# The seam of an adaLN + attention + mixture-of-experts kernel: shared-expert product ahead of the last batch's transposes, and GpSimd's last sends without pauses

## The chip, the cores and the metric

The program runs on one core of one Trainium2 chip. A core has five engines with their own instruction streams: TensorE (PE, matmuls and transposes into PSUM), VectorE (DVE), ScalarE (ACT), GpSimd (POOL) and SyncE (SP, which issues DMAs); they meet at semaphores. The metric is the device time of the program in microseconds (us), lower is better, here the median of a few runs.

## The reference

For x of 8 batches x 1024 tokens x 128 features: two adaptive layer norms, a local attention and a mixture of experts.

```python
mod = (silu(c) @ wmod).reshape(8, 6, 1, 128)          # sa, ca, ga, sb, cb, gb; |ga|, |gb| >= 0.25
h = layernorm(x) * (1 + ca) + sa
w = exp(tanh((h @ W + b) @ h.T / distance)); w[diagonal] = 0; w /= sum(w) + 1e-7
x = x + ga * (w @ h)
h = layernorm(x) * (1 + cb) + sb
top2 = top_k(h @ Wg, 2); combine = softmax(top2 values) at the 2 of 8 experts, else 0
sparse = sum over e of combine[e] * (relu(h @ W1[e] + b1[e]) @ W2[e] + b2[e])
shared = relu(h @ Ws1 + bs1) @ Ws2 + bs2
out = x + gb * (sparse + shared)
```

Hidden width is 512, all in float32.

## The kernel before, in words

The work has three stretches. **Attention** goes batch by batch (8 batches, B = 8); within batch b the router of batch b-1 or b-2 is worked out as well. **The seam** is what lies between the last attention product and the first expert: it finishes the residual and the router of the last batch (number 7), and fills TensorE with the shared expert, which needs no routing, for eight tiles of 512 tokens (n = 0 to 7). **The experts** then go over 47 tiles of sorted rows, and the rest of the shared expert and the output follow.

The order on every engine is written out by hand, one function per engine; nothing is scheduled by a tool. Semaphores are the only link between the engines, and each engine takes its own list strictly in order, so one late semaphore holds all that stands behind it on that engine.

The names that the change and the prediction touch, with the lines of the profile:

- `shared_up(n)` on TensorE: 12 matmuls of 128x512 (three for each of four parts, L1746 to L1748) from the split halves of the tokens into the four banks of `score`. It needs both halves of the tokens of tile n (`split_x`: ACT rounds, L958; DVE takes the remainder, L1285) and the `relu` of tile n-1 (ACT, L968), which empties those banks.
- `shared_down(n)`: 16 matmuls (32 in the trace's count, which has two records for each float32 one), L1954, from `hidden` into one of two banks; it needs `relu(n)`. ACT takes the result out in `evacuate_shared(n)`, L987.
- `transpose_h2(7, half)`: four transposes, L1729, of the normalised rows of batch 7 (`last_xhat`, which lies in `rows_all`). ACT scales and stores them in `stage_h2t` (L849), and `gate_logits(7)` (8 matmuls of 128x8, L1787) makes the router's logits of them.
- On DVE `moments_2(7)` (L1075, L1079) and `normalise_2(7)` (L1169, 8 instructions) make `last_xhat`; between them GpSimd's `rstd_2(7)` (L555, L557) makes the reciprocal standard deviation. `last_rows` (L1431 to L1433) makes the two copies of the rows to be sent and overwrites `last_xhat`, so it waits for the transposes. `choose(7)` (L1219 to L1228) picks two experts, `count_chosen(7)` (L1234 to L1242) counts, TensorE's `ranks(7)` (L1793, L1794) sums over partitions, `take_ranks(7)` (L1252) and `assign(7)` (L1261 to L1277) give each row its place and end in the semaphore `slots_ready`.
- TensorE's `total_ranks` (L1968) gives the final counts; DVE's `total_counts`, `large_tiles`, `small_tiles` and `small_table` (L1489 to L1483) make the tables of tiles.
- GpSimd's `send_next()` is one indirect DMA (L577): 128 rows of 130 floats from SBUF to their places in the table `rows_x` in DRAM. A batch has 16 of them (m = 0 to 7 from the first copy, 8 to 15 from the second). At the seam 36 are left: 4 of batch 5, 16 of batch 6, 16 of batch 7; the first of a batch waits for that batch's `slots_ready`.
- SP's queue at the seam: 8 stores of padding rows (L427, once the counts are there), the first three experts' weights (L401), then a wait until all rows of all batches have landed (L438), and the loads of the first three tiles of rows (L409). TensorE's `transpose_rows(0, 0)` (L2005) is the first instruction that needs such a tile; it stands between `shared_down(6)` and `shared_down(7)`.

Of the kernel before, what the change touches and what calls it, by code (L numbers as in the profile page):

```python
# [35 lines left out]
B, S, D = 8, 1024, 128  # L36
# [74 lines left out]
def adaln_moe(nc, x, c_t, wmod, w_att, b_att, wg, packs, out):  # L111
    with ExitStack() as ctx:
# [376 lines left out]
        def _(pool):  # L489
# [237 lines left out]
            send_next()  # L727
            send_next()
            send_next()
            send_next()  # L730
            send_next()
            send_next()
            send_next()
            send_next()
            send_next()
            rstd_2(B - 1)
            send_next()
            send_next()
            send_next()
            send_next()  # L740
            send_next()
            send_next()
            pool.wait_ge(hidden_ready, 5)
            send_next()
            send_next()
            send_next()
            send_next()
            send_next()
            send_next()
            send_next()  # L750
            send_next()
            send_next()
            send_next()
            pool.wait_ge(hidden_ready, 9)
            send_next()
            send_next()
            send_next()
            send_next()
            pool.wait_ge(hidden_ready, 12)
            send_next()  # L760
            send_next()
            send_next()
            send_next()
            send_next()
            send_next()
            send_next()

# [32 lines left out]
        def _(act):  # L800
# [192 lines left out]
            evacuate_shared(0)  # L993
            stage_h2t(B - 1, 0)
            stage_h2t(B - 1, 1, xt_ps[0])
            split_x(3, 1, shared_rows(3))
            split_x(4, 0, shared_rows(4))
            relu(2, w_shared, 0)
            gap_exponent(B - 1)
            evacuate_shared(1)  # L1000
            relu(3, w_shared, 1)
            split_x(5, 1, shared_rows(5))
            evacuate_shared(2)
            split_x(6, 0, shared_rows(6))
            relu(4, w_shared, 0)
# [64 lines left out]
        def _(dve):  # L1070
# [452 lines left out]
            normalise_2(B - 1, last_xhat)  # L1523
            last_rows()
            route_chain[B - 1] = choose(B - 1)
            count_chosen(B - 1, route_chain[B - 1])
            take_ranks(B - 1)
            split_x(3, 1, shared_rows(3))
            assign(B - 1)
            split_x(4, 0, shared_rows(4))  # L1530
            total_counts()
            large_tiles()
            split_x(5, 1, shared_rows(5))
            small_tiles()
            small_table()
            split_x(6, 0, shared_rows(6))
# [554 lines left out]
```

## Time and profile before

| | us |
|---|---|
| median of 3 runs (lowest, highest) | 650.17 (649.95, 651.16) |
| the profiled execution, its own time | 649.77 |
| its span, first to last instruction | 648.0 |
| TensorE busy | 611.2 (94%) |
| DVE, ACT, POOL busy | 460.6 (71%), 401.9 (62%), 344.2 (53%) |
| mean granted TensorE clock | 0.987 of full speed |

The profile is of one execution. Times in it are counted from the first instruction. "Idle before" in square brackets is time in which the engine stood still before an instruction, with the instruction that released it. The granted clock is 1.00 at 2.4 GHz and 0.50 at 1.2 GHz; a value between is the mean over a slice in which it changed. TensorE is busy in nearly every slice; of the 40 slices of 16.2 us only the first, the last and the nineteenth, from 291.6 to 307.8 us, are under 8 tenths: this nineteenth, at 6 tenths and with a granted clock of 7 tenths, is the seam.

### The profile page before, as it was taken

The page shows a single profiled execution, that of the slowest core. Times are in us where ns is not written, and L with a number is a line of the kernel's source. Part 1 is how long each engine was busy: PE and PEld are TensorE (multiplying, and loading weights), DVE is VectorE, ACT ScalarE, POOL GpSimd, SP SyncE. Part 2 cuts the span into 40 slices and gives each one's busy share as a digit, 9 for nine tenths or more (in the row PEclk, how much of TensorE's full clock was granted, in tenths as well). Part 3 has the DMA queues.
Part 4 walks back from the last instruction along what each step waited for, and adds up shares of the span by engine and source line. Part 5 has one row for each costly group of instructions (what it writes and reads, how often), then busy time and mean ns, then how long its engine had stood idle before and what let it go on. Part 6 is the DMA issues. An engine that isn't in the chain of part 4 may idle for free.

```text
span 648.0 us, 13360 instructions
## 1 busy us (share of the span) xinstructions
PE 611.2 (94%) x4311; PEld 557.7 (86%) x4311; DVE 460.6 (71%) x1403; ACT 401.9 (62%) x643; POOL 344.2 (53%) x341
## 2 busy tenths in 40 slices
PE   3898999999999998986999999999999999999995
PEld 2586988898889897885999999999999999999995
DVE  7889888898989898984632666776545545453788
ACT  3588787878787876554356555565655656555441
POOL 4541614766666666767560566666655556556000
PEclk9999999999999999987999999999999999999999
DMA  7140000111111110111166466556666666611982
GB/s 291 43 163 2 1 1 10 38 33 34 35 34 34 34 39 33 42 43 46 59 206 201 149 176 204 185 177 198 187 214 187 185 196 191 201 33 35 360 306 114
DMA packets 29885, 76.44 MB, mean 118 GB/s; under 512 B 7126, under 2 KB 11374, under 8 KB 29712
## 3 DMA queue, kind: packets, MB, share of 16 engines
q1 hardware_dynamic: 20480, 58.49, 27.8%
q0 software_dynamic: 8640, 16.93, 7.7%
q8 instruction: 23, 0.38, 0.3%
q10 hardware_dynamic: 720, 0.47, 0.2%
q14 instruction: 22, 0.18, 0.1%
HBM read 53.53 MB, written 23.24 MB: 118 GB/s over the span
## 4 chain that ended last, share of the span: by engine, by line
PE 49%; DVE 3%; issue 1%; ACT 0%; ACTq 0%
PE value L1954 24%; PE score L1746 7%; PE score L1748 7%; PE score L1747 7%; PE value L2005 2%; PE misc L1954 1%; PE misc L2005 1%; PE misc L1787 1%; PE value L2044 1%; DVE res L1659 0%; DVE rows_all L1169 0%; ACT work L968 0%; DVE rows_all L1657 0%; DVE rows_all L1658 0%; DVE rows_all L1655 0%
## 5 line engine op out<-in xcount | busy, mean ns | idle before, releaser
L781 POOL DMA_INDIRECT rows_z<-tile_y,tags x138 | 143.1, 1037 | 110.1 <-DVE tile_y L1571 48.6
L1746 PE MATMUL score<-h_hi,h_lo 128*128 128x512 f32 (+1 forms) x252 | 93.8, 372 | 2.1 <-DVE h_hi L1285 1.8
L1774 PE MATMUL value<-w_ring,work 128*128 128x129 f32 x768 | 93.5, 279 | 2.0 <-ACT work L841 1.9
L1774 PEld LDWEIGHTS value<-w_ring,work 128*128 128x128 f32 x768 | 91.1, 195 | 4.3 <-ACT work L841 2.5
L968 ACT ACTIVATE work<-score,w_ring 128x512 f32<-128x512 f32 (+1 forms) x96 | 53.1, 615 | 58.8 <-PE score L1748 57.2
L1748 PE MATMUL score<-h_hi,h_lo 128*128 128x512 f32 (+1 forms) x252 | 88.6, 352 | 0.0
L1747 PE MATMUL score<-h_hi,h_lo 128*128 128x512 f32 (+1 forms) x252 | 88.3, 350 | 0.0
L577 POOL DMA_INDIRECT rows_x<-work,slot x64 | 64.8, 1012 | 39.8 <-issue 15.2
L839 ACT ACTIVATE work<-work 128x1024 f32<-128x1024 f32 x64 | 67.2, 1050 | 26.6 <-DVE work L1182 26.4
L1182 DVE TENSOR_TENSOR work<-score,lw 128x1024 f32<-128x1024 f32 x64 | 76.5, 1214 | 1.8 <-PE score L1748 1.2
L1954 PE MATMUL value<-w_ring,work 128*128 128x128 f32 x640 | 75.4, 275 | 0.0
L1954 PEld LDWEIGHTS value<-w_ring,work 128*128 128x128 f32 x640 | 73.3, 192 | 0.0
L841 ACT ACTIVATE work<-work 128x1024 f32<-128x1024 f32 x64 | 67.8, 1059 | 2.0
L968 ACT ACTIVATE work<-score,rows_all 128x256 f32<-128x256 f32 (+1 forms) x92 | 43.8, 547 | 38.6 <-PE score L1748 37.8
L968 ACT ACTIVATE work<-score,w_shared 128x512 f32<-128x512 f32 x64 | 40.3, 684 | 41.0 <-PE score L1748 39.6
L1746 PE MATMUL score<-q_hi,h_lo 128*128 128x512 f32 x128 | 53.8, 420 | 4.8 <-DVE work L1182 4.3
L1289 DVE TENSOR_TENSOR h_lo<-w_ring,h_lo 128x512 fp32r<-128x512 f32 x24 | 16.6, 693 | 55.8 <-ACT h_lo L961 55.7
L1954 PE MATMUL value<-rows_all,work 128*128 128x128 f32 x464 | 55.4, 275 | 0.0
L1746 PEld LDWEIGHTS score<-h_hi,h_lo 128*128 128x128 f32 x252 | 47.6, 189 | 7.9 <-DVE rows_all L1191 1.9
L1954 PEld LDWEIGHTS value<-rows_all,work 128*128 128x128 f32 x464 | 53.6, 192 | 0.1
L1748 PEld LDWEIGHTS score<-h_hi,h_lo 128*128 128x128 f32 x252 | 47.4, 188 | 6.6
L1747 PEld LDWEIGHTS score<-h_hi,h_lo 128*128 128x128 f32 x252 | 47.7, 189 | 4.9
(253 smaller groups left out, 1218.2 us busy)
## 6 DMA issues: line engine op xcount, KB each, us to landing
w_ring<-packs SPq DMA_DIRECT2D x24, 578.0 KB, 3.8
rows_all<-packs SPq DMA_DIRECT2D x23, 578.0 KB, 3.9
lw<-rows_x SPq DMA_DIRECT2D x24, 260.0 KB, 3.5
res<-x SPq DMA_DIRECT2D x8, 512.0 KB, 6.0
h_t<-rows_z SPq DMA_DIRECT2D x3, 1024.0 KB, 9.7
mod<-mod_rows SPq DMA_DIRECT2D x1, 2560.0 KB, 10.0
rows_z<-tile_y,tags POOLq DMA_INDIRECT x142
rows_all<-rows_z SPq DMA_DIRECT2D x2, 1024.0 KB, 12.4
```

The lines of the kernel that those rows point to most:

```text
L577: nc.gpsimd.indirect_dma_start(rows_x[:, :], bass.IndirectOffsetOnAxis(ap=slot[b % 2][:, k, g:g + 1], axis=0), (rows_1, rows_2)[k][b % 2][ ...
L781: nc.gpsimd.indirect_dma_start(rows_z[:, :], bass.IndirectOffsetOnAxis(ap=tags[pos][:, k, 0:1].bitcast(I32), axis=0), tile_y[par][:, k, :] ...
L839: nc.scalar.activation(prob[:, t % 4, :], prob[:, t % 4, :], ACT.Tanh).then_inc(tanh_done, 1)
L841: nc.scalar.activation(prob[:, t % 4, :], prob[:, t % 4, :], ACT.Exp).then_inc(exp_done, 1)
L968: ins = nc.scalar.activation(hidden[par][:, c, 0:rows], score[:, c, 0:rows], ACT.Relu, bias=w[:, B1_AT + c:B1_AT + c + 1])
L1182: nc.vector.tensor_tensor(prob[:, t % 4, :].rearrange("p (h n) -> p h n", h=2), score[:, 2 * (t % 2):2 * (t % 2) + 2, :], lw[:, at:at + S] ...
L1746: nc.tensor.matmul(out, a_lo, b_hi, start=True, stop=False)
L1747: nc.tensor.matmul(out, a_hi, b_lo, start=False, stop=False)
L1748: return nc.tensor.matmul(out, a_hi, b_hi, start=False, stop=True)
L1774: ins = nc.tensor.matmul(value[:, s // 3, c0:c0 + D + 1], prob[:, t % 4, s * P:(s + 1) * P], normal[b % 3][:, t, :], start=(t == 0 and s % ...
L1954: ins = nc.tensor.matmul(bank[:, k * D:(k + 1) * D], hidden[part][:, c, k * P:(k + 1) * P], w[:, W2_AT + c * D:W2_AT + (c + 1) * D], start ...
L2005: ins = nc.tensor.transpose(xt_ps[pos % 2][:, k * P:(k + 1) * P], tile_x[pos][:, k, 0:D], ident[:, :])
```

## The change

Two parts, no new instruction in either.

1. TensorE, ACT and DVE take another order at the seam. On TensorE `shared_down(1)` now stands ahead of the two transposes of batch 7, `shared_up(3)` between these and `gate_logits(7)`, and `shared_up(4)` ahead of `total_ranks`. ACT's `relu(2)`, `evacuate_shared(1)` and the splits of tiles 3 and 4 stand ahead of `stage_h2t(7)`; DVE's splits of tiles 3 and 4 stand ahead of `last_rows` and `choose(7)`, and its split of tile 5 ahead of `total_counts`.
2. GpSimd calls `rstd_2(7)` after 7 of the 36 sends instead of 9, and its three waits on `hidden_ready` among the sends (ACT's `relu` of tiles 2, 4 and 5) are gone.

```diff
-            send_next()            # 9 of these
+            for _ in range(7):
+                send_next()
             rstd_2(B - 1)
...
-            pool.wait_ge(hidden_ready, 5)
...
-            pool.wait_ge(hidden_ready, 9)
...
-            pool.wait_ge(hidden_ready, 12)
...
+            for _ in range(29):
+                send_next()
@@ ScalarE
             evacuate_shared(0)
+            split_x(3, 1, shared_rows(3))
+            relu(2, w_shared, 0)
+            split_x(4, 0, shared_rows(4))
+            evacuate_shared(1)
             stage_h2t(B - 1, 0)
             stage_h2t(B - 1, 1, xt_ps[0])
-            split_x(3, 1, shared_rows(3))
-            split_x(4, 0, shared_rows(4))
-            relu(2, w_shared, 0)
-            gap_exponent(B - 1)
-            evacuate_shared(1)
             relu(3, w_shared, 1)
             split_x(5, 1, shared_rows(5))
+            gap_exponent(B - 1)
             evacuate_shared(2)
+            relu(4, w_shared, 0)
             split_x(6, 0, shared_rows(6))
-            relu(4, w_shared, 0)
@@ VectorE
             normalise_2(B - 1, last_xhat)
+            split_x(3, 1, shared_rows(3))
             last_rows()
+            split_x(4, 0, shared_rows(4))
             route_chain[B - 1] = choose(B - 1)
             count_chosen(B - 1, route_chain[B - 1])
             take_ranks(B - 1)
-            split_x(3, 1, shared_rows(3))
             assign(B - 1)
-            split_x(4, 0, shared_rows(4))
+            split_x(5, 1, shared_rows(5))
             total_counts()
             large_tiles()
-            split_x(5, 1, shared_rows(5))
@@ TensorE
             shared_up(2)
+            shared_down(1)
             pe.wait_ge(rank_used, B - 1)
             transpose_h2(B - 1, 0, misc, last_xhat)
             transpose_h2(B - 1, 1, xt_ps[0], last_xhat)
+            shared_up(3)
             gate_logits(B - 1)
-            shared_down(1)
+            shared_down(2)
             ranks(B - 1)
-            shared_down(2)
-            shared_up(3)
+            shared_up(4)
             total_ranks()
-            shared_up(4)
             shared_down(3)
```

On TensorE, from the end of `shared_up(2)` on, before (`rows_all` is batch 7's normalised rows, `w_shared` the shared expert's product down, `wg_sb` the logits, `prefix` the ranks):

```order
L1729 MATMUL misc<-ident,rows_all 128x128 [waits ln2_xhat,rank_used]
L1729 MATMUL misc<-ident,rows_all 128x128 x3
L1729 MATMUL value<-ident,rows_all 128x128 [waits ln2_xhat]
L1729 MATMUL value<-ident,rows_all 128x128 x3
L1787 MATMUL misc<-wg_sb,h2_t 128x8 [waits h2t_staged]
L1787 MATMUL misc<-wg_sb,h2_t 128x8 x7
L1954 MATMUL value<-w_shared,work 128x128 [waits hidden_ready]
L1954 MATMUL value<-w_shared,work 128x128 x7
L1954 MATMUL value<-w_shared,work 128x128 [waits hidden_ready]
L1954 MATMUL value<-w_shared,work 128x128 x7
L1793 MATMUL misc<-prefix2,before 128x8 [waits chosen_ready]
```

and after, from the same place (in the changed file the lines have numbers lower by 36):

```order
L1918 MATMUL value<-w_shared,work 128x128 [waits hidden_ready]
L1918 MATMUL value<-w_shared,work 128x128 x7
L1918 MATMUL value<-w_shared,work 128x128 [waits hidden_ready]
L1918 MATMUL value<-w_shared,work 128x128 x7
L1693 MATMUL misc<-ident,rows_all 128x128 [waits ln2_xhat,rank_used]
L1693 MATMUL misc<-ident,rows_all 128x128 x3
L1693 MATMUL value<-ident,rows_all 128x128 [waits ln2_xhat]
L1693 MATMUL value<-ident,rows_all 128x128 x3
L1710 MATMUL score<-h_hi1,h_lo0 128x512 [waits hidden_ready,x_split,w_split]
L1711 MATMUL score<-h_hi1,h_lo0 128x512
```

`shared_down(1)` has moved from behind the logits to ahead of the transposes, and `shared_up(3)`, whose first two rows end this piece, stands where the logits followed the transposes.

On GpSimd, from the first send of batch 6 on, before (`row` and `rows_all` are the two copies of batch 6's rows, `work` those of batch 7):

```order
L577 DMA rows_x<-row,slot 67840x130 [waits slots_ready]
L577 DMA rows_x<-row,slot 67840x130 x4
L555 TENSOR_SCALAR rstd<-moments 128x8 [waits ln2_moments]
L557 TENSOR_TENSOR rstd<-rstd,minus_half 128x8 [waits ln2_pool_step]
L577 DMA rows_x<-row,slot 67840x130 x3
...
L577 DMA rows_x<-work,slot 67840x130 [waits slots_ready]
L577 DMA rows_x<-work,slot 67840x130 x4
L577 DMA rows_x<-work,slot 67840x130 [waits hidden_ready]
L577 DMA rows_x<-work,slot 67840x130 x2
L577 DMA rows_x<-work,slot 67840x130 [waits last_second]
L577 DMA rows_x<-work,slot 67840x130 [waits hidden_ready]
L577 DMA rows_x<-work,slot 67840x130 x6
```

and after:

```order
L577 DMA rows_x<-row,slot 67840x130 [waits slots_ready]
L577 DMA rows_x<-row,slot 67840x130 x2
L555 TENSOR_SCALAR rstd<-moments 128x8 [waits ln2_moments]
L557 TENSOR_TENSOR rstd<-rstd,minus_half 128x8 [waits ln2_pool_step]
L577 DMA rows_x<-row,slot 67840x130 x5
L577 DMA rows_x<-rows_all,slot 67840x130 [waits second_rows]
L577 DMA rows_x<-rows_all,slot 67840x130 x7
L577 DMA rows_x<-work,slot 67840x130 [waits slots_ready]
L577 DMA rows_x<-work,slot 67840x130 x7
L577 DMA rows_x<-work,slot 67840x130 [waits last_second]
L577 DMA rows_x<-work,slot 67840x130 x7
```

The reciprocal standard deviation has moved ahead of two sends, and the waits on `hidden_ready` among the sends of batch 7 are gone.

## Rows read from the trace of the kernel before

**Rows 1.** Stretches: length; PE, PEld, DVE, ACT, POOL busy; granted clock; DMA share, GB/s.

```profile
301.17:310.68 9.51, 8.64 (x39) 8.24 (x40) 6.49 (x34) 5.11 (x9) 7.07 (x9) 0.50 0.16 52
322.48:345.03 22.55, 22.55 (x166) 21.07 (x165) 7.41 (x30) 12.85 (x21) 11.07 (x12) 1.00 0.63 195
345.03:588.00 242.97, 242.76 (x1850) 229.41 (x1849) 137.39 (x346) 141.78 (x287) 139.73 (x135) 1.00 0.57 176
```

**Rows 2.** Timeline of TensorE at the seam: start, duration, instruction, count.

```profile
301.17 1.09 PE L1729 MATMUL misc<-ident,rows_all 128*128 128x128 f32 x4 [4.14 <-DVE rows_all L1169]
303.98 3.58 PE L1787 MATMUL misc<-wg_sb,h_t 128*128 128x8 f32 x16 [0.87 <-ACT h_t L849]
312.62 0.29 PE L1793 MATMUL misc<-prefix,before 128*128 128x8 f32 x2
312.98 3.82 PE L1954 MATMUL value<-w_shared,work 128*128 128x128 f32 x32
341.45 3.74 PE L1954 MATMUL value<-w_shared,work 128*128 128x128 f32 x32
345.03 0.60 PE L2005 MATMUL value<-ident,lw 128*128 128x128 f32 x4
345.46 3.74 PE L1954 MATMUL value<-w_shared,work 128*128 128x128 f32 x32
```

**Rows 3.** Timeline of GpSimd at the seam.

```profile
296.81 0.25 POOL L555 TENSOR_SCALAR rstd<-moments 128x8 f32<-128x8 f32 x1
316.58 1.28 POOL L577 DMA_INDIRECT rows_x<-work,slot  x1 [3.74 <-DVE token_no L1277]
324.74 0.96 POOL L577 DMA_INDIRECT rows_x<-work,slot  x1 [1.82 <-ACT work L968]
330.57 0.96 POOL L577 DMA_INDIRECT rows_x<-work,slot  x1 [0.98 <-ACT work L968]
338.14 0.96 POOL L577 DMA_INDIRECT rows_x<-work,slot  x1 [0.30 <-issue]
```

**Rows 4.** Timeline at the seam: ACT's `relu(1)`, then DVE.

```profile
292.66 2.65 ACT L968 ACTIVATE work<-score,w_shared 128x512 f32<-128x512 f32 x4 [3.64 <-PE score L1748]
298.86 2.17 DVE L1169 TENSOR_SCALAR rows_all<-res,moments,rstd 128x128 f32<-128x128 f32 x8 [5.13 <-POOL rstd L557]
303.21 1.23 DVE L1431 TENSOR_TENSOR rows_all<-rows_all,mod 128x1024 f32<-128x1024 f32 x1 [2.18 <-issue]
307.61 0.22 DVE L1219 COPY logits<-misc 128x64 f32<-128x64 f32 x1 [0.78 <-PE misc L1787]
310.65 0.75 DVE L1242 TENSOR_TENSOR prefix<-prefix 128x64 f32<-128x64 f32 x3
313.17 0.22 DVE L1252 TENSOR_TENSOR place<-prefix,misc 128x64 f32<-128x64 f32 x1 [1.77 <-PE misc L1794]
313.38 0.69 DVE L1285 TENSOR_TENSOR h_hi<-h_t,h_hi 128x512 fp32r<-128x512 f32 x1
316.13 0.17 DVE L1277 TENSOR_SCALAR token_no<-token_no 128x8 f32<-128x8 f32 x1
```

**Rows 5.** SP's queue: first row loads (timeline), its waits, and landing times by line, 328 to 345 us.

```profile
340.82 1.37 SPq L409 DMA_DIRECT2D lw<-rows_x  x3
SPq L438 <- DMA rows_x<-work,slot: 5.3, 1, 5.3
DMA to landing us min/median/max: 2.8/3.1/3.4
DMA to landing us min/median/max: 2.5/3.7/5.7
```

**Rows 6.** TensorE where the clock moved or might have, around 280 us.

```profile
276.00:277.00 1.00, 0.83 (x6) 0.77 (x6) 0.42 (x4) 1.00 (x2) 0.19 (x1) 0.77 0.21 67
276.68 5.38 PE L1774 MATMUL value<-w_ring,work 128*128 128x129 f32 x32 [0.17 <-ACT work L841]
284.20 0.47 PE L1746 MATMUL score<-h_hi,h_lo 128*128 128x512 f32 x1 [1.80 <-DVE h_hi L1285]
```

More of the change, by code:

```diff
@@ L725, in send_next @@
                 scatter(b, m)
-            send_next()
[L728 to L735, printed above, removed]
-            rstd_2(B - 1)
[L737 to L742, printed above, removed]
-            pool.wait_ge(hidden_ready, 5)
[L744 to L753, printed above, removed]
-            pool.wait_ge(hidden_ready, 9)
[L755 to L758, printed above, removed]
-            pool.wait_ge(hidden_ready, 12)
[L760 to L766, printed above, removed]
+            for _ in range(7):
+                send_next()
+            rstd_2(B - 1)
+            for _ in range(29):
+                send_next()
             def send(i, pos, paced=True):
```

## The prediction

> **What bounds the kernel now.** I read the table of stretches first. From 345.03 us, where the first expert's rows are transposed, to 588 us TensorE is busy in 242.76 of 242.97 us [rows 1]: the whole tail moves with the start of `transpose_rows(0, 0)`, and a microsecond gained ahead of it is kept. Next the timeline of TensorE at the seam [rows 2]: it stands still for 4.14 us before batch 7's transposes and for 0.87 us before the logits, and from 301.17 to 310.68 it runs at 0.50 of its clock, the 1.2 GHz level [rows 1]. From 322.48 on nothing stops it [rows 1]. Third, GpSimd and SP [rows 3, 5]: GpSimd waits 3.74 us for batch 7's places, then sends 16 times with two pauses; SP waits 5.3 us for the last rows to land and loads the first tiles at 340.82. Such a load lands in 2.8 to 3.4 us, so the rows lay ready at 343.6 to 344.2, about 1 us ahead of TensorE's need at 345.03. Two chains thus end nearly together there: TensorE's own work, and the route of the rows. The question is how far each moves; the later one decides.
>
> **Change, TensorE's chain.** `shared_up(2)` ends at 301.17 - 4.14 = 297.0 as before; the next instruction could have started at 296.9. Now `shared_down(1)` does, since ACT's `relu(1)` is done at 295.31 [rows 4]. A product down takes 3.58 us from start to next start (341.45 to 345.03 [rows 2]); I use 3.5 between products of the same kind: 300.4. The transposes behind it need `last_xhat`. GpSimd begins `rstd_2` two sends earlier. A send and its gap are 0.96 + 0.30 = 1.26 us [rows 3], so that is 2.5 us, and L1169 ends at 298.86 + 2.17 - 2.5 = 298.5 [rows 4], 1.9 us before TensorE comes: the 4.14 us of idling go whole. What is late next is TensorE's own list. Two transposes of 0.43 (345.03 to 345.46 [rows 2]): 301.3. `shared_up(3)` takes 2.8 us (the 22.55 us from 322.48 on hold four products down and three up: (22.55 - 14.1) / 3 [rows 1]): 304.1. It covers ACT's storing of the transposes, whose second half was the 0.87 us of idling; that goes too. The logits took 3.58 us at half clock [rows 2], so 1.8 now: DVE has them at 306.0. `shared_down(2)` ends at 309.4. `ranks(7)` needs `count_chosen`, which before ended at 310.65 + 0.75 = 311.4, 3.8 us after DVE took the logits (307.61), while TensorE came at 312.62 only [rows 2, 4]. Now: 306.0 + 3.8 = 309.8. TensorE idles 0.4 us, a new and small wait; behind it stands `shared_up(4)`, for which nobody else waits yet. Ranks take 0.36 us (312.62 to 312.98), and from 312.98 to 322.48 lay one product down, two up and `total_ranks`, so the last is 9.5 - 3.5 - 5.6 = 0.4. `shared_down(3)` starts at 309.8 + 0.4 + 2.8 + 0.4 = 313.4 instead of 322.48, 9.1 us earlier: 5.0 us of idling less the 0.4, and half of the 9 busy us at half clock. The remaining 22.55 us would bring TensorE to the transpose of rows at 335.9. One stop may come in: DVE's split of tile 6 stands behind its tables, which start with `total_ranks`, and TensorE now gets from there to `shared_up(6)` 2.8 us sooner. That costs 0 to 2.8 us; I take 0.3, and what the rows leave idle at the end covers it up to 2.5: 336.2.
>
> **Change, the route of the rows.** ACT and DVE work moved ahead of `choose` fills idling: the split of tile 3 (0.7 us) lies between L1169 and the end of the transposes; `last_rows` can start at 301.4, takes three products of 1.2 us [rows 4] to 305.1, and the split of tile 4 ends at 305.8. The logits come at 306.0. This cover is 0.2 us thin; if it is gone, the places are late by at most the 0.7 us of the split. From the ranks' start to L1252 are 0.55 us, and from L1252 to the end of L1277 3.13 us, with a split of 0.69 between that has now been moved ahead [rows 2, 4]. I take 2.6 for the rest (2.4 if the split goes whole, 3.1 if semaphores need the time): 309.8 + 0.55 + 2.6 = 313.0. GpSimd started 0.28 us after L1277 (316.30 to 316.58): 313.3 now, 3.3 us earlier. GpSimd itself is free of batch 6 at 316.58 - 3.74 = 312.84 [rows 3], as before, since the pair L555, L557 only changes places with two sends; with its gap of 0.30 that is 313.1. It would allow hardly more.
>
> The pauses are idling of 1.82 and 0.98 us where a gap is 0.30 [rows 3]: 1.5 + 0.7 = 2.2 us go. The third wait, among batch 6's sends, I price at 0: batch 7 waited 3.74 us behind them for its places, and this cover, though down to 0.2 us, is whole, because the wait never held a send. In sum the last send starts 3.3 + 2.2 = 5.5 us earlier, at 332.6. The loads followed it by 340.82 - 338.14 = 2.7 us [rows 3, 5]: 335.3. SP is free for them: it waited 5.3 us, and its stores and weights, which hang on `total_ranks`, also start over 5 us earlier. The rows land at 338.1 to 338.7; I take 338.6. The wide bound is the landing of the sends, 2.5 to 5.7 us with a median of 3.7 where weight loads are under way [rows 5]: if the last one took 5.7 instead of 2.7, the rows would be there at 341.6.
>
> The Trainium skill (DMA: Bandwidth & Descriptors, section Queues, rings and completion order) says that each DMA engine goes round the queues that have work, a packet at a time; sends packed closer beside weight loads should land later. The trace agrees in kind, 2.5 to 5.7 us here. The last send keeps its distance from the weights, since both move alike, so by the rule the sum stays unless that distance shrinks; this is the second rival.
>
> **The sum.** TensorE comes at 336.2, the rows at 338.6: the rows decide, and TensorE idles about 2.5 us before `transpose_rows(0, 0)`, which starts at 338.7 instead of 345.03, 6.3 us earlier: 5.5 us of the rows' route and about 0.9 that they had to spare. Some 2.5 us of TensorE's gain are not used. The profiled execution took 649.77 us: 643.5. The median of the runs is 0.4 above it, so I forecast 643.9, by itself 643.2 to 644.9 (places 0.2 earlier or 0.7 later, rows 0.5 either way).
>
> **The rivals.**
>
> *The clock falls.* TensorE stood still for 4.14 us and ran at 0.50 afterwards. In the microsecond from 276 on, after transposes, logits and gaps, it fell too (0.77). Before 284.20 it stood still for 1.80 us, and the product there took the full clock's 0.47 us [rows 1, 2, 6]. My 2.5 us lie between. The short fall made 32 small matmuls take 5.38 us instead of 3.74 [rows 2, 6], 1.6 more; `shared_down(7)`, right behind the stop, would pay this: 645.5. If it falls in the seam as well, around the logits and the stop of 0.4, it is 647.1. For it: a stop of over 2 us is new at that place. Against: dense products on both sides. Chance 0.27.
>
> *The last send lands later.* With 3 us more among weight loads the rows come at 341.6: gain 3.3, 646.9. For it the 5.7 of [rows 5], against it the 2.7 that the last send needed before. Chance 0.10.
>
> *It doesn't reach the end.* Should the places come no earlier and the sends keep some other pace, only the spare 0.9 us or less would show: 649.3 to 650.2. The pauses alone, which no data needed, speak against it. Chance 0.04.
>
> *Slower.* GpSimd's sends stretch beside DVE. The one at 316.58, with a DVE split beside it, took 1.28 us and not 0.96 [rows 3]. Batch 7's 16 sends now start closer to DVE's splits and run wholly beside its tables. They must lose 6.3 us to undo the gain, 0.4 each, a step of 1.66 instead of 1.26; at 0.5 each it is 8 us and 651.9. Against it: the sends at 324.74 and 330.57 took 0.96 each. Chance 0.04. The Trainium skill (SBUF — State Buffer, section SBUF: two separate sides) describes this mechanism: VectorE's two-port instructions lock GpSimd out of writing descriptors while they run. By it a send could lose no more than the instruction beside it lasts; no row here shows more than 0.3.
>
> **How the numbers follow.** Forecast 0.55 (643.9), clock 0.27 (645.5), landing 0.10 (646.9), nothing 0.04, slower 0.04. The range of 8 in 10 holds the forecast's own, the clock's case and part of the third: 643.0 to 646.8. Less than 0.2% of 650, 1.3 us, this kernel's runs cannot tell from no change. Faster by more 0.92, within 0.04, slower 0.04.
>
> **What would show it.** TensorE: no idling before batch 7's transposes and before the logits, clock 1.00 from 297 to 336, `ranks` near 309.8 after a stop of 0.4. GpSimd: `rstd_2` near 294.3, first send of batch 7 at 313.3, the last at 332.6. SP: row loads at 335.3. TensorE again: idle for about 2.5 us before `transpose_rows(0, 0)` near 338.7; if 0.50 follows, the first rival holds. I am wrong if the first send of batch 7 comes after 315, if the last needs over 3.5 us to land, or if TensorE idles among the first experts as it did not before.

## The result, and the profile after

The changed kernel takes 647.53 us (median of 6 runs, 646.46 to 647.72); the kernel before, on the same chip, 650.22. The ratio is 0.9961, 95% interval [0.9949, 0.9973]: 2.7 us faster by the medians, where the prediction said 6.3 and its range ended at 646.8. The profiled execution took 647.72, its span is 646.0, 2.0 less than before. Its times stand about 0.27 us later than before's from the attention stage on (batch 6's first send at 290.71 instead of 290.44). In the brackets of the rows, "issue" marks idle time that the profile puts down to no other instruction.

TensorE at the seam of the changed kernel, its timeline, answering [rows 2]:

```profile
297.19 3.73 PE L1918 MATMUL value<-w_shared,work 128*128 128x128 f32 x32
300.75 0.60 PE L1693 MATMUL misc<-ident,rows_all 128*128 128x128 f32 x4
...
304.37 1.85 PE L1751 MATMUL misc<-wg_sb,h_t 128*128 128x8 f32 x16
306.08 3.82 PE L1918 MATMUL value<-w_shared,work 128*128 128x128 f32 x32
310.10 0.39 PE L1757 MATMUL misc<-prefix,before 128*128 128x8 f32 x2 [0.21 <-DVE prefix L1206]
...
341.29 0.72 PE L1969 MATMUL value<-ident,lw 128*128 128x128 f32 x4 [4.29 <-DMA lw<-rows_x]
341.80 5.31 PE L1918 MATMUL value<-w_shared,work 128*128 128x128 f32 x32
346.95 0.38 PE L1969 MATMUL misc<-ident,lw 128*128 128x128 f32 x2
...
349.94 0.60 PE L1969 MATMUL value<-ident,lw 128*128 128x128 f32 x4
```

Down to `shared_down(6)`, which ends at 337.0 (336.2 was forecast, and the shift is 0.27 of the difference), TensorE does what was forecast: the stop of 4.14 us is gone, so is that of 0.87, and the logits take 1.85 us instead of 3.58. Then it waits 4.29 us for the first rows, not 2.5, and `shared_down(7)` takes 5.31 us instead of 3.74. The stretches (columns as in [rows 1]) show the clock:

```profile
297.19:337.00 39.81, 39.20 (x283) 36.16 (x281) 22.33 (x103) 20.94 (x35) 29.55 (x29) 1.00 0.37 120
341.29:346.95 5.66, 5.66 (x36) 5.66 (x37) 0.77 (x2) 0.60 (x1) 0.00 (x0) 0.70 0.97 324
346.95:590.00 243.05, 242.84 (x1844) 229.18 (x1843) 137.07 (x347) 143.44 (x289) 142.74 (x138) 1.00 0.56 171
```

From 297 to 337 us the granted clock is 1.00, where before it was 0.50 for 9.5 us. Behind the new stop it falls. From the first transposes of rows to the third ones (the second x4 row of L1969) are 8.65 us; before they were 352.02 - 345.03 = 6.99. The third transposes are a good mark: the span ends 296.06 us behind them (646.0 - 349.94), before 295.98 (648.0 - 352.02), and 295.9 to 296.6 in the profiled executions of all fourteen kernels below. All that the change did to the time stands ahead of them.

GpSimd's timeline, answering [rows 3]:

```profile
302.00 1.94 POOL L577 DMA_INDIRECT rows_x<-row,slot  x1 [0.30 <-issue]
...
305.51 1.43 POOL L577 DMA_INDIRECT rows_x<-rows_all,slot  x1 [0.30 <-issue]
...
313.55 1.26 POOL L577 DMA_INDIRECT rows_x<-rows_all,slot  x1 [0.31 <-issue]
315.12 0.96 POOL L577 DMA_INDIRECT rows_x<-work,slot  x1 [0.30 <-issue]
317.94 0.97 POOL L577 DMA_INDIRECT rows_x<-work,slot  x1 [1.87 <-issue]
...
335.87 0.96 POOL L577 DMA_INDIRECT rows_x<-work,slot  x1 [0.30 <-issue]
```

DVE beside it, with the end of batch 7's places (L1241), answering [rows 4]:

```profile
301.88 1.23 DVE L1395 TENSOR_TENSOR rows_all<-rows_all,mod 128x1024 f32<-128x1024 f32 x1 [2.52 <-issue]
...
305.43 0.68 DVE L1249 TENSOR_TENSOR h_hi<-h_t,h_hi 128x512 fp32r<-128x512 f32 x1
306.26 0.23 DVE L1183 COPY logits<-misc 128x64 f32<-128x64 f32 x1 [0.15 <-PE misc L1751]
...
313.08 0.17 DVE L1241 TENSOR_SCALAR token_no<-token_no 128x8 f32<-128x8 f32 x1
313.29 0.69 DVE L1249 TENSOR_TENSOR h_hi<-h_t,h_hi 128x512 fp32r<-128x512 f32 x1
```

The places are ready at 313.25, as forecast (313.0, and the 0.27), but GpSimd is still sending batch 6, until 314.81. Its wait of 3.74 us has turned into lateness. The pauses are gone, and an idle time of 1.87 us with no releaser has come in. SP follows (first row load, then SP's wait; [rows 5] before):

```profile
338.37 1.37 SPq L409 DMA_DIRECT2D lw<-rows_x  x3
SPq L438 <- DMA rows_x<-work,slot: 8.7, 1, 8.7
```

The chain of waits of this stretch, 286 to 346 us (some of its pieces: start, length, what), names GpSimd's row as what TensorE waits for:

```profile
302.00 1.94 POOL rows_x L577
...
316.08 1.87 issue
...
335.87 2.28 DMA rows_x<-work,slot
338.37 2.78 DMA lw<-rows_x
```

Of the stretch, 52.0% are sends (`POOL rows_x L577`) and 22.9% is "issue", most of it the gaps between them. From batch 6's first send at 290.71 nothing of another engine holds this row any more, apart from what DVE does to it.

### The profile page after: what moved, and what is told of

Same layout as the page of the kernel before. It is cut to its first block, busy times and chain, and to the rows that moved or that the text cites. A ratio compares the mean times of both kernels' runs of the same rounds, so it can differ in the third digit from the quotient of the medians.

```text
span 646.0 us, 13359 instructions
## 1 busy us (share of the span) xinstructions
PE 609.2 (94%) x4311; PEld 555.7 (86%) x4311; DVE 461.2 (71%) x1403; ACT 402.3 (62%) x643; POOL 345.7 (54%) x341
## 4 chain that ended last, share of the span: by engine, by line
PE 66%; DVE 17%; POOL 7%; issue 6%; ACT 3%; DMA 1%; POOLq 0%; DVEq 0%; ACTq 0%; SPq 0%
PE value L1918 21%; PE value L1738 11%; PE score L1710 9%; PE score L1712 8%; PE score L1711 8%; POOL rows_x L577 5%; DVE rows_all L1168 2%; DVE stats L1039 2%; DVE rows_all L1155 2%; PE value L1969 2%; DVE work L1146 2%; PE misc L1751 2%; PE misc L1918 1%; PE misc L1693 1%; POOL rstd L557 1%
## 5 line engine op out<-in xcount | busy, mean ns | idle before, releaser
L577 POOL DMA_INDIRECT rows_x<-work,slot x64 | 64.7, 1011 | 35.8 <-issue 17.7
```

The lines of the kernel that those rows point to most:

```text
L577: nc.gpsimd.indirect_dma_start(rows_x[:, :], bass.IndirectOffsetOnAxis(ap=slot[b % 2][:, k, g:g + 1], axis=0), (rows_1, rows_2)[k][b % 2][ ...
```

## The experiments

Theory A: GpSimd's unbroken row of sends, from batch 6's first one to batch 7's last, sets when the rows arrive; TensorE idles for them, and its clock pays for the idling. Its rival: batch 7's places, that is the chain over TensorE and DVE, set it. Each ratio below is to the kernel before on the same chip; changed kernels are compared with each other only through it.

**The two parts alone.** `order_only` is the changed kernel with GpSimd's old list (nine sends, `rstd_2`, 27 sends with the three waits); `sends_only` is the kernel before with the new list, and keeps the old orders of TensorE, ACT and DVE. The edit of the first, against the changed kernel:

```diff
-            for _ in range(7):
-                send_next()
...
             rstd_2(B - 1)
-            for _ in range(29):
-                send_next()
...
+            pool.wait_ge(hidden_ready, 5)
...
+            pool.wait_ge(hidden_ready, 9)
...
+            pool.wait_ge(hidden_ready, 12)
...
```

> Part 1 of the change alone: the new order on TensorE, ACT and DVE, GpSimd's list as in the kernel before (reciprocal standard deviation after 9 sends, three waits on hidden_ready). Theory A, that GpSimd's own row of sends sets when the first experts' rows arrive (in the changed kernel batch 6's last send ends at 314.8 us, 1.6 us after the places of batch 7 are ready): the two late waits are met before they are reached, since relu of tile 4 now comes at about 313 and that of tile 5 at 320, so the last send stays near 335.9 and the time is that of the changed kernel, 647.5 within 0.6. Theory B, that the places of batch 7 set it and the pauses cost their 2.2 us, as the prediction summed it: 649.5 or more. Both: TensorE idles about 0.4 us before batch 7's transposes.

Measured: 646.62 us, ratio 0.9938 [0.9921, 0.9955].

> Part 2 alone: the order of the kernel before on TensorE, ACT and DVE, GpSimd's reciprocal standard deviation two sends earlier and no waits on hidden_ready. Theory A: GpSimd's row of sends sets the end, and it is the same row as in the changed kernel; the idling before the transposes shrinks from 4.1 to 1.6 us, so the places come at 310 to 314, still no later than batch 6's sends end; TensorE comes to the rows' transpose at 339 to 342.5: 647.0 to 648.2, nearly the whole gain of the change. Theory B (places and TensorE's order decide, the order is worth 3 us or more by itself): 648.5 to 650.

Measured: 646.32 us, ratio 0.9935 [0.9911, 0.996]. TensorE's waits from 286 to 346 us (columns: waited for; us in total, times, longest), first with the orders alone, then with the sends alone:

```profile
PE value L2005 <- DMA lw<-rows_x: 2.9, 1, 2.9
PE misc L1729 <- DVE rows_all L1169: 0.6, 1, 0.6
```

```profile
PE misc L1693 <- DVE rows_all L1133: 1.6, 1, 1.6
PE misc L1751 <- ACT h_t L813: 1.1, 1, 1.1
```

With the orders alone the stop before the rows was there, though GpSimd had its old list (last send at 336.12). The waits on `hidden_ready` held nothing, since TensorE now came early: the pauses were a result of TensorE's lateness, and either part takes them away. With the sends alone TensorE was the late one: its clock still was at 0.50 from 301 to 305 us, behind the stops ahead of the logits; before the rows there was no stop, and no fall of the clock. Its last send was at 334.19, 44.13 us behind batch 6's first, where the changed kernel takes 45.16. So each part alone gives, within the intervals, at least as much as the two together (0.9938 and 0.9935 against 0.9961); both came out faster than theory A had put them (647.5, and 647.0 to 648.2), though their intervals still reach its ranges. They don't add up: in the changed kernel, what the orders gain on TensorE beyond the rows is spent on waiting and on the slower clock behind it.

**Delay one side, then the other.** `pool_delay` has one operation of GpSimd of 1.67 us behind the ninth of the 29 sends, `dve_delay` two DVE operations of 0.69 us between `take_ranks` and `assign` of batch 7:

```diff
-            for _ in range(29):
+            for _ in range(9):
+                send_next()
+            nc.gpsimd.tensor_tensor(idle_p2[:, :], ones[:, 0:G], minus_half[:, 0:G], ALU.pow)
+            for _ in range(20):
                 send_next()
...
             take_ranks(B - 1)
+            wide = ones[:, :].rearrange("p (o d) -> p o d", o=1).to_broadcast([P, K, D])
+            nc.vector.tensor_tensor(tile_y[2][:, :, :], wide, wide, ALU.add)
+            nc.vector.tensor_tensor(tile_y[1][:, :, :], wide, wide, ALU.add)
             assign(B - 1)
```

> The changed kernel with one more GpSimd instruction of 1.67 us (a power of 128x8, its result unused) among batch 6's sends, after the ninth of the 29. Theory A (GpSimd's row is the path): the last send and the time move by the whole 1.7 to 1.9 us, 649.3. Rival, that the row has slack (places, landing of rows or weight loads decide): less than 0.5 more, 647.5 to 648.0.

Measured: 649.58 us, ratio 0.9995 [0.9982, 1.0009]. One of its ten executions took 3475.96 us, for no reason on record; it counts in the median and not in the ratio.

> The changed kernel with two more DVE instructions of 0.69 us (128x512 sums, results unused) between take_ranks and assign of batch 7, so its places are ready 1.3 us later, at 314.6. Theory A: they are still ready before batch 6's last send ends (314.8), time unchanged at 647.5, within 0.4. Theory B (places decide): 1.3 us more, 648.8.

Measured: 647.83 us, ratio 0.9961 [0.9945, 0.9977]. TensorE's wait for the rows in the first (4.2 us in the second):

```profile
PE value L1973 <- DMA lw<-rows_x: 6.2, 1, 6.2
```

1.67 us more on GpSimd cost 2.2 us by the ratios (0.9995 against 0.9961, intervals apart). In the trace the row, from batch 6's first send to batch 7's last, took 46.45 us instead of 45.16, 1.3 more, and behind the longer stop the stretch from the first to the third transposes took 9.60 instead of 8.65. (This execution was 1.3 us ahead when the row began and TensorE 1.9 ahead at the stop, so the 6.2 are not the operation's doing alone.)

The two DVE operations put the places only 0.9 us later (314.16 instead of 313.25), which is less than the intervals of the time can resolve. The trace decides: batch 6's last send ended at 314.92, behind the places, and batch 7's first one followed it after the usual gap of 0.30, without a wait. A holds and its rival falls: the places have slack, 1.6 us in the changed kernel, and GpSimd's row has none.

**What stretches the sends.** The three products of `last_rows` and the splits of tiles 3, 4 and 5 work on 8 elements a row only, so most of batch 7's rows and of three tiles' low halves is left out; the list of sends stays:

```diff
-                rows = src.shape[-1]
...
+                rows = 8 if isinstance(n, int) and n in (3, 4, 5) else src.shape[-1]
...
-                step(nc.vector.tensor_tensor(last_xhat[:, :, :], last_xhat[:, :, :], scale, ALU.mult))
...
+                step(nc.vector.tensor_tensor(last_xhat[:, :, 0:1], last_xhat[:, :, 0:1], scale[:, :, 0:1], ALU.mult))
...
```

> The changed kernel with DVE's three products of last_rows cut from 128x1024 to 128x8 and the splits of tiles 3, 4 and 5 from 128x512 to 128x8 (batch 7's rows and three tiles' low parts are thus not computed; nothing else changes). It asks whether the stretched sends are DVE's doing. Theory A (a send that starts just behind a large DVE operation waits for it): the sends at 302.00 (1.94), 305.51 (1.43) and 313.55 (1.26) take 0.96 each, batch 6 ends near 313.1 instead of 314.81, and the last send and transpose_rows(0, 0) move by 1.5 to 1.75 us: TensorE at 339.6, time near 646 (ratio 0.9935). Rival (the length is the sends' own, by their rows or their place in the queue): the same three sends stay long and the time is that of the changed kernel. The extra 1.57 us before batch 7's second send: if it is DVE's doing it goes, if not it stays.

Measured: 646.04 us, ratio 0.9928 [0.9904, 0.9952]. The timeline of GpSimd, the same sends:

```profile
301.88 0.96 POOL L577 DMA_INDIRECT rows_x<-row,slot  x1 [0.30 <-issue]
...
312.03 0.96 POOL L577 DMA_INDIRECT rows_x<-rows_all,slot  x1 [0.30 <-issue]
313.47 0.96 POOL L577 DMA_INDIRECT rows_x<-work,slot  x1 [0.48 <-DVE token_no L1241]
316.11 1.05 POOL L577 DMA_INDIRECT rows_x<-work,slot  x1 [1.67 <-issue]
...
334.40 0.96 POOL L577 DMA_INDIRECT rows_x<-work,slot  x1 [0.30 <-issue]
```

The three stretched sends take 0.96 us again, batch 6 ends at 312.99, and the last send is 1.47 us earlier (the row took 43.83 us instead of 45.16): DVE stretched them. A send beside a split that was left whole still took 1.45 (322.53). The extra gap stayed, so it is not the work of the operations that were made small. The time agrees, though its interval still overlaps that of the changed kernel by a little.

**What the stop costs.** Matmuls that nobody reads, ahead of `transpose_rows(0, 0)`, 32 of them in `keep_clock` and 16 in `keep_clock16`:

```diff
             shared_down(6)
+            for k in range(32):
+                ins = nc.tensor.matmul(misc[:, (k % 4) * D:(k % 4 + 1) * D], w_shared[:, 0:P],
+                                       w_shared[:, W2_AT:W2_AT + D], start=True, stop=True)
             transpose_rows(0, 0, True)
```

> The changed kernel with 32 matmuls of 128x128 (the shape of a product down, operands from w_shared, results in misc, read by nobody) between shared_down(6) and transpose_rows(0, 0) on TensorE. They take 3.5 us of the 4.3 in which TensorE stood still there. Theory A (the rows' route, GpSimd's sends, sets the start of transpose_rows(0, 0); the stop itself costs another 1.6 us because the clock falls to 0.50 behind it): the stop shrinks to 0.8 us, the transposes start at 341.3 as before, the granted clock stays near 1.00, shared_down(7) takes 3.7 instead of 5.31, and the time is 1.6 us less, about 645.9 at a before of 650.2 (ratio 0.9936). Rival (the clock's fall is not caused by the stop, or its loss is made up behind it): clock 0.50 from 342 again, ratio 0.996.

Measured: 648.59 us, ratio 0.998 [0.9968, 0.9992]. The expectation had the filler's size wrong: 32 took 7.31 us and outlasted the wait, the transposes started at 343.37. But with no stop the clock stayed at 1.00 and the product took 3.74 us.

> As the kernel with 32 unused matmuls ahead of transpose_rows(0, 0), with 16 of them: one took 0.23 us there (7.31 us for 32, two instructions each), so that the 32 outlasted the wait by some 2 us; 16 take 3.7 us of the stop of 4.3. Theory A (the stop makes the clock fall, and the fall costs 1.6 us): the transposes start with the rows at 341.0 to 341.3 after a stop of about 0.6, the clock stays near 1.00, shared_down(7) takes 3.7 us; 1.6 us less than the changed kernel, ratio 0.9936. Rival (the saved 1.6 us are spent in a later wait): ratio 0.996.

Measured: 646.03 us, ratio 0.995 [0.9933, 0.9967]. Its TensorE:

```profile
341.27 0.66 PE L1969 MATMUL value<-ident,lw 128*128 128x128 f32 x4 [1.57 <-DMA lw<-rows_x]
341.77 3.74 PE L1918 MATMUL value<-w_shared,work 128*128 128x128 f32 x32
...
348.30 0.60 PE L1969 MATMUL value<-ident,lw 128*128 128x128 f32 x4
```

From first to third transposes 7.03 us instead of 8.65: the fall costs 1.6 us, as the rival had priced it. In time, 0.9950 against 0.9961, the intervals don't tell the two kernels apart.

**Fill the stop with work.** `down7_first` has `shared_down(7)` ahead of the transposes (the first two pairs of lines); `down7_assign6` besides `assign(6)` ahead of `add_attended(7)` on DVE; `down7_fill` is the first with 8 unused matmuls behind the product:

```diff
-            transpose_rows(0, 0, True)
             shared_down(FRONT - 1)
+            transpose_rows(0, 0, True)
...
+            assign(B - 2)
             add_attended(B - 1)
-            assign(B - 2)
```

> The changed kernel with shared_down(7) ahead of transpose_rows(0, 0) on TensorE: the product fills the stop instead of standing behind it. Theory A (TensorE idles because rows come late): the transposes still start at 341.3, after a stop of about 0.5 instead of 4.29; the clock stays high; expert_up(0, 0), which started at 347.09, starts when tile 0 is split, at 343.4: 3.7 us earlier; time about 644.0 (ratio 0.9905). Rival (the stretch behind the seam has a bound of its own, such as weights or DVE): the gain ends within some 10 us and under 1.5 us of it is left, ratio over 0.994.

Measured: 645.72 us, ratio 0.9923 [0.9904, 0.9941].

> As the kernel with shared_down(7) ahead of transpose_rows(0, 0), and on DVE assign(6) ahead of add_attended(7), so that batch 6's places come about 1.1 us earlier. Theory A (GpSimd's row of sends from batch 6's places on is the path, and batch 7's places have 1.5 us to spare): the whole row, the last send and the row loads are 1.1 us earlier (337.3 instead of 338.4); TensorE, which had 0.5 us of stop left, gains 0.5, and the rest stays as spare time: 643.5 (ratio 0.9897). Rival (batch 7's places or DVE bind): the last send moves by less than 0.4, or batch 7's first send waits for the places, and the time is that of the other kernel or more, since add_attended comes later for batch 7's chain.

Measured: 644.97 us, ratio 0.9911 [0.9894, 0.9929].

> As the kernel with shared_down(7) ahead of transpose_rows(0, 0), with 8 unused matmuls (1.8 us) between the two, in what was left of the stop (1.84 us there). Theory A: the rows decide the start of the transposes as before, and without a stop the clock stays high; there it was 0.50 from 343.8 to 347, which cost about 1.6 us, so the time is 1.6 us less, ratio 0.990. Rival (the stop of 1.2 us behind the transposes, in which tile 0 is split, is enough to make the clock fall): 0.50 again behind it and ratio 0.9923.

Measured: 645.39 us, ratio 0.9921 [0.9903, 0.9939]. TensorE with the product alone moved:

```profile
341.53 0.66 PE L1969 MATMUL value<-ident,lw 128*128 128x128 f32 x4 [1.84 <-DMA lw<-rows_x]
343.65 0.76 PE L1710 MATMUL score<-h_hi,h_lo 128*128 128x512 f32 x1 [1.24 <-issue]
...
348.05 0.60 PE L1969 MATMUL value<-ident,lw 128*128 128x128 f32 x4
```

By the ratios that is 2.5 us less than the changed kernel, where 3.7 were expected: the stop was still 1.84 us, since the row loads came 3.7 us behind the last send (338.72 and 335.01) and not 2.5 (the last section has the cause), and the matmuls behind it ran slow, at a granted clock of 0.50 from 343.8 to 347. With `assign(6)` moved, batch 7's first send waited 1.03 us for its places and the last was no earlier (335.82): the rival held, and the two times are not told apart. With 8 unused matmuls the clock was 1.00 from 343 to 349, but that execution's loads came 4.5 us behind its last send (341.43 and 336.95), and the timed ratio shows no gain: inconclusive. All three beat the kernel before and, by the ratios, the changed one; the one edit that they share is `shared_down(7)` ahead of the rows.

**The extra gap.** In every kernel so far but the one before, it stood ahead of batch 7's second send, 1.4 to 2.0 us long, whatever DVE did. First the place in GpSimd's program was moved by 16 fulfilled waits (`for _ in range(16): pool.wait_ge(lw_ready, 1)` behind the seventh send), then the count of sends, by more of them in the attention stage:

> The changed kernel with 16 waits that are long fulfilled on GpSimd ahead of rstd_2(7), that is behind the seventh send. They take next to no time each; they move every later instruction of GpSimd 16 places down its program. It asks for the extra gap of 1.57 us that stands before batch 7's second send in five of the kernels run so far, whatever DVE and SP do then. Theory F (the gap belongs to a place in GpSimd's instruction stream, as when the next piece of the program has to be brought in): the gap moves to an earlier send by 3 to 8 sends, into the last ones of batch 6, with nothing else changed; the time stays that of the changed kernel, ratio 0.996 to 0.997. Rival S (the gap belongs to batch 7's first send, its places or its rows): it stays before batch 7's second send, near 317.9.

Measured: 647.65 us, ratio 0.9968 [0.9953, 0.9983].

```profile
315.87 1.26 POOL L577 DMA_INDIRECT rows_x<-work,slot  x1 [0.30 <-DVE token_no L1243]
318.68 0.97 POOL L577 DMA_INDIRECT rows_x<-work,slot  x1 [1.56 <-issue]
```

It stayed where it was. The other idea came from a count: the gap stands ahead of the 114th send of the execution, and one of 4.15 us ahead of the 242nd, 128 later. `extra6` adds six, `extra20` twenty (`1 <= b <= 4 and m < 5`), and `down7_extra20` has `shared_down(7)` moved as well:

```diff
                     scatter(b, m)
+                    if b == 1 and m < 6:
+                        pool.wait_ge(extra_set, 2)
+                        nc.gpsimd.indirect_dma_start(next(rows_s)[:, :], bass.IndirectOffsetOnAxis(ap=extra_at[:, 0:1], axis=0),
+                                                     extra_row[:, :], None).then_inc(extra_sent, 16)
...
+            pool.wait_ge(extra_sent, 16 * 6)
             rstd_2(B - 1)
```

> The changed kernel with 6 further sends of GpSimd (indirect DMAs of 128 rows, the size of the others, from a constant tile into memory that nobody reads) in the attention stage of batch 3, long before the seam. It asks what the extra gap of GpSimd's row hangs on: in the traces run so far it stands ahead of the 114th send of the execution (113 before it), and a second one of 4.15 us ahead of the 242nd, 128 later. Theory R (the gap comes once in 128 sends, whatever these are): with 6 sends more it moves 6 sends of the original ones forward, to stand ahead of batch 6's 12th send (near 306 to 309) instead of batch 7's second, and the later one ahead of the 236th original send; its length 1.4 to 2; the time that of the changed kernel, ratio 0.996. Rival S (the gap belongs to batch 7's first send): it stays ahead of batch 7's second send.

Measured: 648.86 us, ratio 0.9979 [0.9969, 0.999].

> The changed kernel with 20 further sends of the same kind, 5 in each of four batches of the attention stage. Theory R: the gap moves 20 sends forward, to batch 5's, ahead of GpSimd's wait for batch 6's places, and is hidden there: between batch 6's first send and batch 7's last no gap over 0.5 us is left. The row is 1.4 to 1.6 us shorter, the last send near 334.3 instead of 335.9, transpose_rows(0, 0) near 339.7; time 645.9 to 646.1, ratio 0.9937, if the extra sends cost nothing in the attention stage (GpSimd is busy for about half of it); up to 1 us of the gain may go there. Rival S: gap and time as in the changed kernel or slower.

Measured: 661.82 us, ratio 1.0178 [1.0164, 1.0192].

> As the kernel with 20 further sends, with shared_down(7) ahead of transpose_rows(0, 0) on TensorE. Theory A with R: GpSimd's row ends 1.5 us earlier than with the product alone moved (ratio 0.9923), TensorE comes to the transposes with the stop of 1.84 almost gone, and the clock stays near 1.00 unless the 1.2 us behind the transposes let it fall: 643.8 to 644.2, ratio 0.990 to 0.9905. Rival: no better than 0.9923.

Measured: 660.99 us, ratio 1.0156 [1.0141, 1.0171]. GpSimd with 6 more sends: batch 6's first, batch 7's first and second, and the gap at the end of the expert stage:

```profile
294.15 1.28 POOL L582 DMA_INDIRECT rows_x<-row,slot  x1 [1.39 <-DVE token_no L1253]
...
318.75 0.96 POOL L582 DMA_INDIRECT rows_x<-work,slot  x1 [0.30 <-issue]
320.01 0.96 POOL L582 DMA_INDIRECT rows_x<-work,slot  x1 [0.30 <-issue]
...
554.26 0.98 POOL L757 DMA_INDIRECT rows_z<-tile_y,tags  x1 [4.15 <-issue]
```

Both theories fail, and none of the three gains came (0.996, 0.9937 and 0.990 to 0.9905 had been expected). The seam's gap was gone from the seam (with 20 more sends as well) without appearing in batch 6, so it doesn't belong to batch 7's send; and the later one stayed ahead of the same send, the 248th of now 276, so it is not a matter of every 128th. The row from first to last send took 43.94 us (to 338.09) instead of 45.16. With 20 more sends a gap of 2.01 us stood among the experts (ahead of the send at 464.35), where the changed kernel has none of that length. The added sends also make GpSimd's program longer, so a place in the program is not excluded. What makes the gap stays open. The added sends were no cure: with 6 the row began 3.4 us later than in the changed kernel, with 20 it began at 306.11, 15.4 us later, so the attention stage paid for them.

## Why the prediction was wrong

**What held.** TensorE's chain: the idling of 4.14 and 0.87 us went, the clock stayed up, the ranks stood at 310.10 after a stop of 0.21 (forecast 309.8 after 0.4), `shared_down(3)` started at 313.57 (313.4). The stop priced at 0.3 was 0.4. Batch 7's places came as forecast, and the pauses went.

**The step that failed** is in the rows' route: GpSimd "is free of batch 6 at 316.58 - 3.74 = 312.84", "as before". It took batch 6's sends over at their old length, though DVE's work beside them had been moved. Three of them stretched, by 0.98, 0.47 and 0.30 us, 1.75 in all; batch 6 ended at 314.81, less the 0.27 that is 1.7 late, and the first send of batch 7 1.55 late: at 315.12, behind the 315 that the prediction had named as a sign of being wrong. `small_dve` shows that it was DVE. "It would allow hardly more", the prediction said, with 0.2 us between this chain and the places; it should have asked what a stretch costs there. Its rival on stretching looked at batch 7's sends alone, and at rows with no more than 0.3 us a send. The trace of the kernel before holds more, outside those rows. One send took 1.38 us (at 271.40, beside a sum from 270.72 to 271.95), and this one 0.47 more than its 0.96, beside a split from 283.38 to 284.06:

```profile
283.45 1.43 POOL L577 DMA_INDIRECT rows_x<-work,slot  x1 [0.30 <-issue]
```

**The second half** is the same term, a steady step of 1.26 us: 1.57 us of extra gap and 0.24 of one more stretched send (324.26), less 0.32 since batch 7's first took 0.96. Together the last send is at 335.87 - 0.27 = 335.6 instead of 332.6: 3.0 us late, of which 1.55 and 1.5 are named. About half of the lateness, the extra gap, thus has no known cause. The landing gave back 0.7: loads 2.5 behind the last send instead of 2.7, and rows 2.9 behind the loads where 3.3 was taken. `transpose_rows(0, 0)` came 4.0 us earlier at the seam, not 6.3.

**The rival that came true** is the clock: behind 4.29 us of idling it fell and cost 1.66 us (8.65 - 6.99), against the 1.6 of the prediction; `keep_clock16` shows the same sum from the other side. It was given 0.27 on a stop of 2.5; the misjudged row made the stop longer. The sum then is 345.03 - 341.29 - 1.66 = 2.08 us, that of the spans 2.0. The rival on landing did not come, and that on slower only in its mechanism: the stretched sends cost about 2 us, not the 6.3 that it needed. The range took the rivals one at a time, though a later row makes the stop longer as well: here both came.

## What to carry to other kernels

When an edit removes a wait in front of a row of sends, price the row afresh: its sends were free to be slow only in that wait's shadow, and what another engine does beside them now counts. Two edits that remove the same lateness from two sides don't add: do one, and then look at which engine waits. Independent work that stands right behind a stop belongs into it (`down7_first`, 2.5 us by the ratios), the more so as the clock may fall there.

## What the runs showed of the hardware

**A send that starts while a large DVE operation runs ends 0.83 us behind that operation.** Large means here 128x512 or 128x1024 with two inputs in SBUF. In the changed kernel the sum at 301.88 ends at 303.11 and the send at 303.94; the splits end at 306.11 and 313.98, their sends at 306.94 and 314.81. It is 0.84 with the orders alone (sum to 304.81, send to 305.65) and with the sends alone (300.64 and 301.48). It also fits the kernel before (DVE, then GpSimd):

```profile
304.47 1.23 DVE L1432 TENSOR_TENSOR work<-rows_all,mod 128x1024 f32<-128x1024 f32 x1
```

```profile
303.01 0.95 POOL L577 DMA_INDIRECT rows_x<-rows_all,slot  x1 [0.30 <-issue]
304.27 1.00 POOL L577 DMA_INDIRECT rows_x<-rows_all,slot  x1 [0.31 <-issue]
305.57 0.96 POOL L577 DMA_INDIRECT rows_x<-rows_all,slot  x1 [0.30 <-issue]
```

The send at 303.01 started ahead of the sum at 303.21 [rows 4] and was not touched. That sum ended at 304.44 and the next at 305.70, and the two later sends, begun in their last 0.17 and 0.13 us, ended at 305.27 and 306.53: 0.83 behind again. So in these rows up to 0.13 us of overlap are free (0.96 less 0.83), and a sum that has a microsecond left costs almost all of it; which of them a send meets is a matter of phase. The 0.83 is not the whole rule: where small operations follow the residual's sum (L1177, 286.98 to 288.20) without a pause, the send at 288.00 ended 1.11 us behind it.

The Trainium skill (SBUF — State Buffer, section SBUF: two separate sides) describes such a lock, held for a whole instruction by whichever of VectorE and GpSimd starts first; it names it for VectorE operations in a two-port mode, and for those with two inputs in SBUF against GpSimd operations that read SBUF. The traces agree with who waits, and show a stall of up to 1.12 us (orders alone, the send at 288.21) beside a sum of 1.21. That a DVE operation waited for a send no run here shows: the sum at 304.29 took its 1.22 us beside a send begun at 304.25.

**The length of a stop did not alone decide the clock.** Behind stops of 4.29, 4.2, 3.62 and 6.2 us it fell each time. Behind 2.94 us (orders alone) it fell, to 0.50; behind 3.03 us (`more_waits`), 3.01 us (`extra6`) and 2.85 us (`extra20`) it stayed at 1.00. The stretch from just ahead of the transposes, in `more_waits`:

```profile
342.00:346.00 4.00, 3.91 (x35) 3.94 (x36) 0.77 (x2) 0.60 (x1) 0.00 (x0) 1.00 0.95 319
```

And behind 1.84 us with 1.24 more soon after it fell. What else counts was not tried.

**A load of instructions held up the last send's rows.** The row loads stood 2.5 to 4.5 us behind the last send in the profiled executions. In the five where that was over 2.7 us (`keep_clock` 2.9, `keep_clock16` 3.5, `down7_first` 3.7, `down7_assign6` 4.2, `down7_fill` 4.5) one packet of 16384 bytes of an instruction queue began 0.4 to 1.6 us behind the last send, and in the eleven others none did. The DMA view of `down7_fill` from 330 to 346 us shows it (queue: packets, MB, share of the 16 DMA engines' time):

```profile
q8 instruction: 1, 0.02, 0.6%
```

The packet ran from 338.53 to 340.13, 1.6 us; fifteen of the last send's sixteen packets of rows had started by 338.66, and the sixteenth started at 340.11. The end of the packet and the start of the sixteenth lie as close in `down7_first` (337.41 and 337.40), `down7_assign6` (338.74 and 338.72) and `keep_clock16` (337.17 and 337.15); which DMA engine a packet ran on the traces don't say, so that the one waited for the other is read from these times. In `keep_clock`, 0.4 us late, they lie 0.37 apart. The last send landed 4.3 us behind its start in `down7_fill`, and 2.3 in the changed kernel, where that queue's packet came at 344.0 only. In the five kernels it came 5.5 to 7.9 us earlier, and all five have TensorE's list changed ahead of the rows, so what the queue loads is probably TensorE's program; that is not shown. (`down7_extra20` has such a change too; there the packet began 5.2 us behind the last send, which had landed.) So an edit of TensorE's list can put such a load onto the rows' route: in the profiled execution of `down7_first` it cost 1.2 us (3.7 less 2.5).
